# Edge filters: one fp32 turn for four chunks, and a bias added by ScalarE and VectorE in the last 25 iterations

**Profile.** The page is one execution under the profiler, slowest core; times in us unless marked ns, Lnnn a source line. Parts: engine busy times, 40 slices in busy tenths (PEclk is TensorE's granted clock), DMA queues, the critical chain, the costliest instruction groups (busy, mean ns, idle before and its releaser), DMA issues. The chain is left out here.

```text
span 5725.2 us, 104182 instructions
## 1 busy us (share of the span) xinstructions
PE 4856.1 (85%) x25138; PEld 3309.6 (58%) x25139; DVE 3876.7 (68%) x7233; ACT 2661.9 (46%) x6623; POOL 3346.1 (58%) x3663
## 2 busy tenths in 40 slices
PE   0789999989999999999999758876777777664998
PEld 0334455547888888888888634442222222264776
DVE  8987566647888888888888667754555555465554
ACT  0677877766666666666666423330000000021333
POOL 1577777766777777767777400007777777533333
PEclk7899999999999999999999878889999999955999
DMA  6555677767777777777777732207777777783776
GB/s 259 219 206 216 243 271 274 277 232 247 250 254 256 249 253 255 251 253 255 251 256 250 238 118 75 75 30 207 208 209 209 209 209 209 164 296 118 134 135 115
DMA packets 412007, 1207.12 MB, mean 211 GB/s; under 512 B 83292, under 2 KB 96816, under 8 KB 411184
## 3 DMA queue, kind: packets, MB, share of 16 engines
q0 software_dynamic: 227488, 725.83, 41.8%
q10 hardware_dynamic: 63360, 234.32, 13.0%
q1 hardware_dynamic: 121104, 246.36, 12.0%
HBM read 819.38 MB, written 386.87 MB: 211 GB/s over the span
## 5 line engine op out<-in xcount | busy, mean ns | idle before, releaser
L1469 POOL DMA_INDIRECT p_got<-table_b,p_index x880 | 837.3, 951 | 912.5 <-ACT p_index L1459 635.1
L831 POOL DMA_INDIRECT p_got<-table_a,p_words x880 | 936.7, 1064 | 562.0 <-DMA p_words<-rows 277.6
L1497 PE MATMUL p_ps_a<-p_got,p_hot 128*128 128x512 f32 x1760 | 832.7, 618 | 310.8 <-DMA p_got<-table_b,p_index 204.8
L368 POOL DMA_INDIRECT rows<-p_stage,p_index x784 | 809.9, 1033 | 414.1 <-issue 347.2
L859 PEld LDWEIGHTS p_ps_a<-p_hot,p_m 128*128 128x128 f32 x5280 | 728.5, 191 | 233.2 <-issue 0.6
L894 ACT ACTIVATE p_hot<-p_hot,p_words 128x128 f32<-128x128 f32 x2640 | 820.0, 389 | 14.8
L392 PE MATMUL p_ps_w<-p_wf,p_h 128*128 128x512 f32 x1568 | 822.5, 606 | 0.0
L944 DVE SCALAR_TENSOR_TENSOR p_sums<-p_sums,edge_keep,p_ps_a 128x1024 f32 x441 | 564.5, 1280 | 349.7 <-PE p_ps_a L862 349.7
L1497 PEld LDWEIGHTS p_ps_a<-p_got,p_hot 128*128 128x128 f32 x1760 | 324.9, 194 | 818.3 <-issue 749.7
L862 PE MATMUL p_ps_a<-p_hot,p_m 128*128 128x128 f32 x5280 | 734.0, 275 | 0.0
L859 PE MATMUL p_ps_a<-p_hot,p_m 128*128 128x128 f32 x5280 | 731.8, 275 | 0.0
(11 more groups left out here) (328 smaller groups left out, 7434.3 us busy)
## 6 DMA issues: line engine op xcount, KB each, us to landing
p_words<-rows ACTq DMA_DIRECT2D x440, 520.0 KB, 4.0
rows<-p_zeros SPq DMA_DIRECT2D x98, 520.0 KB, 2.7
p5b_rows<-moe SPq DMA_DIRECT2D x112, 256.0 KB, 3.4
agg<-p_sums SPq DMA_DIRECT2D x49, 512.0 KB, 4.5
p_agg<-agg SPq DMA_DIRECT2D x49, 512.0 KB, 4.7
p_got<-table_a,p_words POOLq DMA_INDIRECT x880
p_got<-table_b,p_index POOLq DMA_INDIRECT x880, 3.7
p_feat<-in_edges SPq DMA_DIRECT2D x98, 128.0 KB, 2.5
```

Source lines behind the costliest of these rows:

```text
L368: nc.gpsimd.indirect_dma_start(out=io["rows"], out_offset=bass.IndirectOffsetOnAxis(ap=index[:, k, c:c + 1], axis=0), in_=stage[:, k, c, : ...
L831: nc.gpsimd.indirect_dma_start(out=got[:, u, c, :], out_offset=None, in_=io["table_a"], in_offset=bass.IndirectOffsetOnAxis(ap=words[:, u, ...
L1469: nc.gpsimd.indirect_dma_start(out=got[:, k, c, :], out_offset=None, in_=io["table_b"], in_offset=bass.IndirectOffsetOnAxis(ap=index[:, k, ...
L1497: nc.tensor.matmul(ps_a[:, g, :], hot[:, u % 2, c, :], got[:, u, c, :], start=(c % 2 == 0), stop=(c % 2 == 1)).then_inc(spent, 1)
```

**Timings so far.**

| quantity | value |
|---|---|
| median time | 5715.06 us |
| the profiled execution: time, span | 5727.05 us, 5725.2 us |
| whole span, busy: TensorE, VectorE, ScalarE, GpSimd | 85%, 68%, 46%, 58% |
| 400 to 500 us (sorting the third piece): TensorE, VectorE, ScalarE, GpSimd busy, granted clock, scatters | 86.79, 82.90, 71.55, 72.02 us, 0.93, 65 |
| 500 to 700 us: the same | 188.35, 113.67, 164.32, 150.34 us, 0.98, 148 |
| 1000 to 1200 us (late iterations): the same | 200.00, 131.73, 159.09, 147.80 us, 1.00, 145 |
| VectorE, mean of one: two operations of the feature split (two quads), `add_softplus` (512 columns) | 426 and 698 ns, 681 ns |
| VectorE, per pair of rows: layer norm arithmetic of `measure_pair` with its gaps | about 4.35 us |

**Computes.**

```python
h = shifted_softplus(f_ij @ Wf1 + bf1)          # 20 -> 128 per edge
W = (h @ Wf2 + bf2) * rcut_ij[:, None]          # 128 -> 512 per edge
...
m_s = s2 * W[:, :2 * F]
m_v = (v2.reshape(e, 2 * F, 3) * W[:, 2 * F:4 * F, None]).reshape(e, 6 * F)
```

**Modification.** Four chunks' features (4 x 32 columns) are turned as one 128x128 fp32 block, and Wf1 stands in four copies, each with zeros outside one chunk's 32 rows, so that four fp32 products of 128 columns give the four chunks' hidden layers. The split of features and weights is gone. In iterations 24 to 48 only chunk 0 of each quad has its bias product; for chunks 1 to 3 ScalarE writes bias times edge weight to a buffer (`bias_share`) in place of its send, and VectorE does the send: product times edge weight plus that share. GpSimd waits for both engines' sends there.

```diff
             def turn(n, u):
...
-                for c in range(4):
-                    mm = nc.tensor.transpose(ps_f[:, c * P:(c + 1) * P].bitcast(F32R),
-                                             split[:, u // 2, 4 * (u % 2) + c].rearrange("p a b w -> p (a b w)"), ident_r[:])
-                mm.then_inc(turned, 1)
...
+                nc.tensor.transpose(ps_f[:, 0:P], feat[:, k, 4 * (u % 2):4 * (u % 2) + 4, :].rearrange("p c w -> p (c w)"),
+                                    ident).then_inc(turned, 1)
...
-                nc.tensor.matmul(ps_h[:, k, :], wf1_r[:], fT[:], start=True, stop=True).then_inc(pre_h, 1)
...
+                for c in range(4):
+                    mm = nc.tensor.matmul(ps_h[:, k, c * P:(c + 1) * P], wf1[:, c, :], fT[:], start=True, stop=True,
+                                          skip_group_check=True)
+                mm.then_inc(pre_h, 1)
+
+            def filters(n, k, c, late):
+
+                if late is None:
+                    pe.wait_ge(sent_ok, ONE + 4 * n + c - 3)
+                elif c == 0:
+                    pe.wait_ge(sent_ok, ONE + 16 * EMB0 + late)
+                else:
+                    pe.wait_ge(sent_by_d, ONE + 3 * late - 3 + c)
+                with_bias = late is None or c == 0
+                if with_bias:
+                    nc.tensor.matmul(ps_w[:, c, :], ones_h[0:65, :], bias[0:65, :], start=True, stop=False)
                 nc.tensor.matmul(ps_w[:, c, :], h[:, k, c * P:(c + 1) * P], wf2[:],
-                                 start=False, stop=True).then_inc(w_ok, 1)
+                                 start=not with_bias, stop=True).then_inc(w_ok, 1)
...
+            def bias_share(n, u, c):
+
+                k, at = u // 2, 4 * (u % 2) + c
+                act.wait_ge(sent_by_d, ONE + 3 * (n - 4 * EMB0) - 3 + c)
+                nc.scalar.mul(share[:, c - 1, :], bias_f[:], stage[:, k, at, W_CUT:W_CUT + 1]).then_inc(shares_ok, 1)
...
-            def filter_step(n, u, i=None, more=True, more_split=True):
+            def send(n, u, c):
+
+                k, at = u // 2, 4 * (u % 2) + c
+                dve.wait_ge(shares_ok, 3 * (n - 4 * EMB0) + c)
+                dve.wait_ge(w_ok, ONE + 4 * n + c + 1)
+                nc.vector.scalar_tensor_tensor(out=stage[:, k, at, 0:D], in0=ps_w[:, c, :],
+                                               scalar=stage[:, k, at, W_CUT:W_CUT + 1], in1=share[:, c - 1, :],
+                                               op0=ALU.mult, op1=ALU.add).then_inc(sent_by_d, 1)
+
+            def filter_step(n, u, i=None, more=True, late=False):
 
                 k = u % 2
-                if k == 0 and more_split:
-                    b = n // 2 + 2 if isinstance(n, int) else 2 * i + u // 2 + 2
-                    split_features(b, u // 2, 16 * i + 16 * (u // 4 + 2))
                 dve.wait_ge(w_ok, ONE + 4 * n)
+                if late:
+                    for c in range(1, 4):
+                        send(n - 1, (u - 1) % 4, c)
                 add_softplus(n + 1, 1 - k)
                 if more:
                     dve.wait_ge(turned, n + 4)
                     dve.wait_ge(pre_h, n + 3)
-                    nc.vector.tensor_copy(fT[:], ps_f[:]).then_inc(fT_ok, 1)
+                    nc.vector.tensor_copy(fT[:], ps_f[:, 0:P]).then_inc(fT_ok, 1)
...
             def embed_pair(j, n, i, following):
 
                 take_turned(2 * j)
-                filter_step(n, 0, i)
+                filter_step(n, 0, i, late=not isinstance(j, int) or j > 0)
                 measure_pair(j + 1, following)
                 take_row(j, 0)
-                filter_step(n + 1, 1, i)
+                filter_step(n + 1, 1, i, late=True)
```

More of the change, by code:

```diff
@@ L174, in sort_and_filter @@
         feat = m.sb("feat", [P, 2, 8, REC])
-        split = m.sb("split", [P, 2, 8, 2, 2, REC], F32R)
-        fT = m.sb("fT", [P, 512], F32R)
-        ident_r = m.sb("ident_r", [P, P], F32R)
+        fT = m.sb("fT", [P, P])
         soft = m.sb("soft", [P, 2, 512])
@@ L180, in sort_and_filter @@
         h = m.sb("h", [P, 2, 512])
-        wf1 = m.sb("wf1", [P, P])
-        wf1_hi = m.sb("wf1_hi", [P, P], F32R)
-        wf1_r = m.sb("wf1_r", [P, P], F32R)
+        wf1 = m.sb("wf1", [P, 4, P])
         wf2 = m.sb("wf2", [P, 512])
         bias = m.sb("bias", [P, 512], BF16)
+        bias_f = m.sb("bias_f", [P, 512])
+        share = m.sb("share", [P, 3, 512])
         ones_h = m.sb("ones_h", [P, P], BF16)
@@ L219, in sort_and_filter @@
         feat_in = [m.sem(f"feat_in{k}") for k in range(2)]
-        split_ok = m.sem("split_ok")
-        wf1_ok = m.sem("wf1_ok")
+        shares_ok = m.sem("shares_ok")
+        sent_by_d = m.primed("sent_by_d")
         turned = m.sem("turned")
@@ L255, in _ @@
             for c in range(4):
-                sp.dma_start(wf1[c * REC:c * REC + N_RBF + 1, :], io["wf1"]).then_inc(w_loaded, 16)
+                sp.dma_start(wf1[c * REC:c * REC + N_RBF + 1, c, :], io["wf1"]).then_inc(w_loaded, 16)
             sp.dma_start(w_s[:], io["w_in_s"]).then_inc(w_loaded, 16)
@@ L266, in _ @@
             sp.dma_start(rec[:], io["edges"]).then_inc(rec_loaded, 16)
-            sp.wait_ge(split_ok, 1)
+            sp.wait_ge(turned, 2)
             load_features(2, 0)
@@ L289, in more_features @@
             def more_features(i, k):
-                sp.wait_ge(split_ok, 2 * i + 3 - k)
+                sp.wait_ge(turned, 4 * i + 6 - 2 * k)
                 load_features(2 * i + 4 - k, k)
@@ L339, in _ @@
             link(nc.gpsimd.tensor_scalar(b_rest[:, 3 * P:], b_rest[:, 3 * P:], Y0, None, ALU.mult))
[L340 to L345, removed]
+            link(nc.gpsimd.tensor_copy(bias_f[:], b_rest))
             for part in range(2):
@@ L361, in _, with scatter_quad @@
             pool.wait_ge(cleared, 16 * N_EDGE_CLR)
[L362 to L370, removed]
+            def scatter_quad(k, quad):
+                for c in range(4 * quad, 4 * quad + 4):
+                    nc.gpsimd.indirect_dma_start(
+                        out=io["rows"], out_offset=bass.IndirectOffsetOnAxis(ap=index[:, k, c:c + 1], axis=0),
+                        in_=stage[:, k, c, :], in_offset=None).then_inc(scattered[k], 16)
+            with pool.Fori(0, EMB0) as i:
+                for u in range(4):
+                    pool.wait_ge(sent_ok, ONE + 16 * i + 4 * u + 4)
+                    pool.sem_inc(passed, 1)
+                    scatter_quad(u // 2, u % 2)
+            with pool.Fori(0, NB - EMB0) as i:
+                for u in range(4):
+                    pool.wait_ge(sent_ok, ONE + 16 * EMB0 + 4 * i + u + 1)
+                    pool.sem_inc(passed, 1)
+                    pool.wait_ge(sent_by_d, ONE + 12 * i + 3 * u + 3)
+                    pool.sem_inc(passed, 1)
+                    scatter_quad(u // 2, u % 2)
             for k in range(2):
@@ L376, in turn @@
             def turn(n, u):
-                pe.wait_ge(split_ok, n // 2 + 1 if isinstance(n, int) else 2 * n[0] + n[1] // 2 + 1)
-                for c in range(4):
-                    mm = nc.tensor.transpose(ps_f[:, c * P:(c + 1) * P].bitcast(F32R),
-                                             split[:, u // 2, 4 * (u % 2) + c].rearrange("p a b w -> p (a b w)"), ident_r[:])
-                mm.then_inc(turned, 1)
+                k = u // 2
+                pe.wait_ge(feat_in[k], 16 if isinstance(n, int) else 16 * n[0] + 16 * (n[1] // 4 + 1))
+                if not isinstance(n, int):
+                    pe.sem_inc(passed, 1)
+                    pe.wait_ge(fT_ok, 4 * n[0] + n[1])
+                elif n:
+                    pe.wait_ge(fT_ok, n)
+                nc.tensor.transpose(ps_f[:, 0:P], feat[:, k, 4 * (u % 2):4 * (u % 2) + 4, :].rearrange("p c w -> p (c w)"),
+                                    ident).then_inc(turned, 1)
             def hidden(n, k):
                 pe.wait_ge(fT_ok, n + 1)
-                nc.tensor.matmul(ps_h[:, k, :], wf1_r[:], fT[:], start=True, stop=True).then_inc(pre_h, 1)
-            def filters(n, k, c):
-                pe.wait_ge(sent_ok, ONE + 4 * n + c - 3)
-                nc.tensor.matmul(ps_w[:, c, :], ones_h[0:65, :], bias[0:65, :], start=True, stop=False)
+                for c in range(4):
[12 more added lines that the diff above has]
+                    nc.tensor.matmul(ps_w[:, c, :], ones_h[0:65, :], bias[0:65, :], start=True, stop=False)
                 nc.tensor.matmul(ps_w[:, c, :], h[:, k, c * P:(c + 1) * P], wf2[:],
-                                 start=False, stop=True).then_inc(w_ok, 1)
+                                 start=not with_bias, stop=True).then_inc(w_ok, 1)
             def turn_x(t, k):
@@ L407, in embed_x, with quad @@
                 mm.then_inc(embedded, 1)
-            def quad(i, u, more_h=True, more_t=True):
+            def quad(i, u, more_h=True, more_t=True, late=None):
                 n = 4 * i + u
                 pe.wait_ge(h_ok, n + 1)
-                filters(n, u % 2, 0)
```

(70 more changed lines are left out.)

**Estimate beforehand.** VectorE was taken to have least slack while it sorts, TensorE to bound later, with GpSimd close behind. Terms of -19 - 18 - 2 + 4 + 3 gave -32 us, 5683 us, range 5658 to 5716.

**After the run.** Slower: a run takes 3.8% more time than it did.

The changed kernel takes 5933.72 us (5930.38 to 5936.93, 4 runs) beside 5713.91 us before: a ratio of 1.0382, 95% interval 1.0369 to 1.0394. It is 220 us slower. Its profiled execution spans 5935.1 us.

The account below looks back on a forecast made before the run.

Parts of the forecast that it names:

- the late stage: Late 100 quads: TensorE's 0.8 us gain eaten by a 1 us stall, +3 us in all, not -19.
- The one stall that it had: Late iterations: TensorE's next chunk waits for VectorE's sends behind 4.35 us of layer norm arithmetic plus a row copy, 1 us.
- three bias products less per quad: Late quads on TensorE: dropping three bias products saves 0.66 us per quad.
- The way to the other side that was named: Late iterations: VectorE's sends delay GpSimd's scatters, holding the staging buffer; 2 us per iteration, 5733 us; slower had chance 0.13.
- TensorE's work: TensorE per quad: 0.53 us swapped for 1.00, early 4.89 to 5.36 us, late 5.52 to 5.33.
- GpSimd's limit: GpSimd's scatters: 1.016 us each plus 0.32 us of issue, so 5.34 us per quad at best.
- The 36 early quads after the sorting: Remaining early quads, after the sorting pieces: each loses 0.1 us, 4 us in all.
- The early gain: Stage before the late quads: start -2, sorting pieces -19 and -18, remaining early quads +4 us.
- The start: Beginning of the kernel: gives 2 us.
- the second sorting piece: 20 quads near 6.7 us, VectorE-bound: about 1.0 us less VectorE work per quad, worth 19 us.
- the third: Third sorting piece, 40 quads near 6.1 us: TensorE at clock 0.93 holds it near 5.65, worth 18 us.

**Why the prediction was wrong.**

Forecast was 5683 us, 32 us faster; measured were 5933.72 us, 220 us slower (5713.91 before).

**The main cause: row loads stuck behind a new wait.** The change removes VectorE's split of the features, and with it the event that told the sync engine that a feature buffer is free. The buffer is now free only when TensorE has turned it: in 350 us of the late iterations the queue waited 251.3 us ahead of its feature loads, where it had waited 24.2. In iterations 24 to 47 the sync engine's queue holds, in this order, the wait for that turn, the feature load, a clearing store and the loads of the next input rows. The prediction priced instructions and one wait of TensorE for VectorE, and left out that queue. In one iteration of the trace the rows landed 7.6 us after the turn began; VectorE was idle 7.2 us per iteration for them (77.3 us in 350), and since it now also had to do the sends, TensorE stood still for up to 9.1 us behind it (97.9 us in those 350). An iteration took 32.5 instead of 22.3 us. With nothing moved but the row loads, put ahead of that wait, the same kernel took 5732.88 us: 201 of the 220 us are gone. It then stood 16 us above the kernel before (5717.0 us, timed beside it). That the wait is held by the issuer and not by the transfer agrees with the Trainium skill, "DMA: Bandwidth & Descriptors", "Anatomy of one DMA": "any semaphore wait happens on the issuing sequencer before dispatch". The trace shows it as the feature load issued 0.5 us after the turn started and the row loads 2.4 us behind that.

**The step that failed** is the late stage: it was put at +3 us in all, and its 24 iterations measured +244.7 us. The wait for the row loads was not a term of it, though it was worth 201 us. The one stall that it had, TensorE waiting for sends that stand behind the layer norm arithmetic and a row copy on VectorE, is real but was put at 1 us per iteration, without a working. With the loads early it measured 2.1 us (a start at 1121.49 where 1119.41 was possible): from the start of the arithmetic to the first send VectorE takes 5.2 us (1115.47 to 1120.69). In 5 of 24 iterations the lower clock behind this stall took 1.7 us more. Together that eats nearly all of what three bias products less per quad were to give, 0.66 us per quad or 2.6 per iteration: with early loads the kernel with the bias shared (5732.88 us) and the one without (5733.01 us) are alike.

The way to the other side that was named, scatters that hold back the staging buffer for 2 us per iteration, wasn't it: in the changed kernel GpSimd waited for VectorE's sends like the others (140.7 us in 350), and no wait of ScalarE for a scatter stands among the waits of these 350 us. It was priced at 5733 us; that the kernel with the loads early took 5732.88 us is chance.

**TensorE's work was priced rightly.** The fp32 form was put at +0.47 us per quad, 24.0 us per late iteration where nothing else limits. Without the sharing and with the loads early, TensorE was busy 200.00 of 200 us and an iteration took 24.0 us. With the sharing two quads took 10.66 us (1100.78 to 1111.44), 5.33 each as forecast. GpSimd's limit was put at 5.34 us per quad and lies lower: its scatters follow each other at 1.27 us there, 5.1 per quad. The 36 early quads after the sorting lost 4.8 us (forecast 4; 4.8 to 7.6 in three other kernels with the same early stage).

**The early gain had the right sign and was put too high.** The start, up to the end of the first sorting piece, gave 2.4 us (forecast 2), the second sorting piece 11.4 (forecast 19), the third 15.2 (forecast 18); in all the early stage gained 24.2 us net where 35 were forecast. Three more kernels, which differ from the changed one only behind this stage, ended it at 682.0, 688.0 and 688.2 us (687.7 in the changed one), so the net gain is 24 to 30 us, and the third piece's is between 15 and 21 us: its miss is within the spread, that of the second piece is not. The second piece had 20 quads in 126.2 us before, 6.3 each and not the 6.7 of the forecast, so it had less to give: it now takes 114.8 us, 5.7 per quad. TensorE's own work, an estimated 5.36 us per quad from its start times, is close below; whether that ended the gain was not tested.

So with the wait for the rows gone the change still does not pay: the 24 to 30 us of the early stage are fewer than the 1.5 to 1.8 us of each of the 25 late iterations, some 37 to 44 us. What the shared bias gives when the sends stand ahead of the layer norm arithmetic was not tested.

**What to carry to other kernels.**

When an operation is removed, list every semaphore that it raised and who waited on it, and ask how much later the replacement event comes; then read the waiting queue in its program order, since everything behind the wait is late too, also what has nothing to do with it. Put loads whose buffers are already free ahead of waits for events that come late. Work that frees TensorE's banks should not be given to an engine that once per iteration has a long stretch of other work, here over 4 us of layer norm: its average load (78% busy with early loads, 156.48 of 200 us) does not show it.

**What the runs showed that was not expected.**

- A stall costs more than its length. In the kernel without the sharing, TensorE idled 3.9 us per iteration and then ran at a granted clock of 0.50 (1.2 GHz), which took 2.75 us more in the iteration that was looked at. In the changed kernel, the chunk after 8.79 us of idle time took 1.87 us from start to start (1128.33 to 1130.20) where 0.86 is usual, and the work up to 1132.55 took 1.5 us more than at the full clock. Of the 11.2 us that an iteration had above TensorE's own 21.3, 9.1 were idle time and some 1.5 this. Even 1.9 us of idle time can be enough: in the kernel with the loads early the clock fell behind such a stall in 5 of 24 iterations, to 0.57 in the 4 us behind the one at 1168.47, and stayed at 1.00 behind the one at 1121.49. Why in these 5 stays open.
- One fp32 turn of 128 columns takes TensorE 0.11 us by start times (1104.03 to 1104.14), against 0.30 us for the four fp32r turns that it replaces and 0.22 us for one fp32 product of 128 columns.
- ScalarE gets no relief from writing a share instead of sending a chunk: 717 ns from SBUF beside 687 ns from PSUM.
